# Draining TensorE before its signals, and linear attention in plain fp32 on the two row halves of the array

## The diff under test

In the expert loop, the routing, the linear attention and the last stage, the signal that a group of TensorE instructions raises moves from the last instruction to a drain behind it. In the linear attention the value products become pairs, one for each token parity, each from 64 rows of the array into a PSUM bank of its own, for two heads at a time. The split into high and low parts goes; the projection is one plain fp32 product of 8 accumulating steps, its weights in zero-padded blocks, and the transposes back become products with two stacked identities. PSUM banks are laid out anew, and the weights are loaded in the matching layout.

```diff
@@ route_tensor, tensor, stage_out: every signal of a group, for example
                 for s in range(4):
                     ins = pe.transpose(ps[:, j % 2, s * P:(s + 1) * P], self.xb[:, j % 4, s], K["ident"][:])
-                ins.then_inc(self.turned, 1)
+                pe.drain().then_inc(self.turned, 1)
...
-                    ins.then_inc(done, 1)
+                    pe.drain().then_inc(done, 1)
...
-                ins.then_inc(self.down, 1)
+                pe.drain().then_inc(self.down, 1)
@@ stage_linear, TensorE
-                    pe.matmul(ps[:, n % 2, :], wv[:, h].rearrange("p a c -> p (a c)"),
-                              xT[:, BC * (k % KP):BC * (k % KP + 1)].rearrange("p b n -> p (b n)"), start=True, stop=True
-                              ).then_inc(v_mm, 1)
+                    for par in range(2):
+                        rows = slice(par * C, (par + 1) * C)
+                        pe.matmul(ps[:, n % 2 * 2 + par, :], wraw[rows, 1, h].rearrange("p a c -> p (a c)"),
+                                  xT[rows, BC * (k % KP):BC * (k % KP + 1)].rearrange("p b n -> p (b n)"),
+                                  start=True, stop=True)
+                    pe.drain().then_inc(v_mm, 2)
...
-                    for part, v in enumerate((vh, vl)):
-                        v = v[:, k % 2].rearrange("p h n -> p (h n)")
-                        ins = pe.matmul(ps[:, 3 + 2 * (k % 2) + half, :], pw[:, jj].rearrange("p a c -> p (a c)"),
-                                        v[:, half * 2048 + jj:(half + 1) * 2048:4],
-                                        start=(jj == 0 and part == 0), stop=(jj == 3 and part == 1))
-                    if jj == 3:
-                        ins.then_inc(o_mm, 1)
+                    ins = pe.matmul(ps[:, 4 + k % 2, :], pwb[:, step].rearrange("p a c -> p (a c)"),
+                                    vg[:, k % 2, par].rearrange("p h n -> p (h n)")[:, jj:HP * BC * P:4],
+                                    start=(step == 0), stop=(step == H3 - 1))
+                    if step == H3 - 1:
+                        pe.drain().then_inc(o_mm, 1)
...
-                        if k >= 1:
-                            pe.wait_ge(t_ev, 2 * k)
-                    ins = pe.transpose(ps[:, (7, 2)[b // 2], step % 4 * P:(step % 4 + 1) * P],
-                                       oT[:, k % 2, b, par].rearrange("p h m -> p (h m)"), K["ident"][:])
+                        if k >= 2:
+                            pe.wait_ge(t_ev, 2 * (k - 1))
+                    ins = pe.matmul(ps[:, 6 + k % 2, step * C:(step + 1) * C],
+                                    oT[:, k % 2, b, par].rearrange("p a h m -> p (a h m)"), twin[:], start=True, stop=True)
@@ stage_linear, ScalarE and VectorE
-                    act.copy(vh[:, k % 2, h], vg[:, n % 4]).then_inc(vh_done, 1)
...
-                    dve.tensor_tensor(vl[:, n // H3 % 2, n % H3], vg[:, n % 4], vh[:, n // H3 % 2, n % H3].bitcast(F32),
-                                      ALU.subtract).then_inc(vl_done, 1)
```

More of the change, by code:

```diff
@@ L789, in _ @@
                                  ).then_inc(loaded, 16)
-                load_linear(sp, A, LW, later, (zeroed, 3))
+                load_linear(sp, A, LW, later)
             @block.gpsimd
@@ L795, in _ @@
                 pool.memset(wbd[:], 0.0).then_inc(zeroed, 1)
-                pool.memset(LW["pbias"][:], 0.0).then_inc(zeroed, 1)
                 ln.pool(pool)
@@ L1056, in route_tensor @@
                                        self.HL[part][:, (4 * k + u) % TH].rearrange("p a c -> p (a c)"), K["ident"][:])
-                ins.then_inc(self.tr_mm, 1)
+                pe.drain().then_inc(self.tr_mm, 1)
             pe.wait_ge(self.gw_split, 2)
@@ L1064, in route_tensor @@
                 if t % 4 == 3:
-                    ins.then_inc(self.lg_mm, 1)
+                    pe.drain().then_inc(self.lg_mm, 1)
         between()
@@ L1070, in route_tensor @@
         pe.matmul(ps[:, 6, :], K["upper"][:], m, start=True, stop=True)
-        pe.matmul(ps[:, 7, :], K["ones"][:], m, start=True, stop=True).then_inc(self.ranked, 1)
+        pe.matmul(ps[:, 7, :], K["ones"][:], m, start=True, stop=True)
+        pe.drain().then_inc(self.ranked, 1)
         pe.wait_ge(self.slotted, 2 * part + 2)
@@ L1408, in _, with load_linear @@
                         mix.combine(dve, then, part)
-def load_linear(sp, A, LW, loaded, zeroed):
+def load_linear(sp, A, LW, loaded):
+    weights = A["L3_attn_qkv_w"].rearrange("c (s a h d) -> s a c h d", s=2, a=2, d=C)
+    bias = A["L3_attn_qkv_b"].rearrange("(s a h d) -> s a d h", s=2, a=2, d=C)
     for k in range(2):
         rows = slice(k * C, (k + 1) * C)
[L1416 to L1419, removed]
+        for s in range(2):
+            for a in range(2):
+                sp.dma_start(LW["wraw"][rows, s, :, a, :], weights[s, a]).then_inc(loaded, 16)
+        sp.dma_start(LW["bq"][rows], bias[0, k], allow_slow_non_contiguous=True).then_inc(loaded, 16)
+        sp.dma_start(LW["bv"][rows], bias[1, k], allow_slow_non_contiguous=True).then_inc(loaded, 16)
         sp.dma_start(LW["lb"][rows], A["L3_attn_lunchbox"]).then_inc(loaded, 16)
[L1421 to L1424, removed]
+        sp.dma_start(LW["praw"][rows], A["L3_attn_proj_w"].rearrange("(j d) o -> d j o", d=C)).then_inc(loaded, 16)
+        sp.dma_start(LW["pbias"][rows], A["L3_attn_proj_b"].rearrange("(o a) -> o a", a=1)).then_inc(loaded, 16)
+    sp.wait_ge(loaded, 16 * 18)
 def stage_linear(nc, sem, A, K, X, WR, weights_in, LW, mix, mix_next):
@@ L1437, in stage_linear @@
     BP = B // PARTS
+    HP = H3 // 2
     with ExitStack() as st:
@@ L1444, in stage_linear @@
         sx = sb("sx", [P, B])
-        wv = sb("wv", [P, H3, 2, C])
-        wq = sb("wq", [P, H3, 2, C])
-        pw = sb("pw", [P, 4, 2, C], F32R)
+        pwb = sb("pwb", [P, H3, 2, C])
+        twin = sb("twin", [P, C])
         wraw, praw, pbias, bq, bv, lb = (LW[n] for n in ("wraw", "praw", "pbias", "bq", "bv", "lb"))
         ls = sb("ls", [P, 1])
[L1450 to L1454, removed]
+        gain = sb("gain", [P, HP, B])
+        vg = sb("vg", [P, 2, 2, HP, BC * P])
+        rxs = sb("rxs", [P, 5, BC * P], F32R)
+        oT = sb("oT", [P, 2, BC, 2, 2, HP, 16])
         own_v, normed, w_ready = (sem("l_" + n) for n in ("ov", "nm", "wr"))
         xt_mm, xt_ev, g_mm, sx_ready = (sem("l_" + n) for n in ("xm", "xe", "gm", "sx"))
-        v_mm, v_ev, vh_done, vl_done, o_mm, o_ev, t_mm, t_ev = (
-            sem("l_" + n) for n in ("vm", "ve", "vh", "vl", "om", "oe", "tm", "te"))
+        v_mm, v_ev, o_mm, o_ev, t_mm, t_ev = (sem("l_" + n) for n in ("vm", "ve", "om", "oe", "tm", "te"))
         def out(g):
@@ L1474, in lend @@
             return t[:, a * TH * E:(a + 1) * TH * E].rearrange("p (x y) -> p x y", x=b)
-        vgf, oTf = vg[:].rearrange("p k n -> p (k n)"), oT[:].rearrange("p g b a h m -> p (g b a h m)")
-        mix_next.routing_room(st, "l", range(1), ps[:], sq=ln.sq, xs=vh[:, 0, 0:4],
+        vgf = vg[:].rearrange("p k a h n -> p (k a h n)")
+        mix_next.routing_room(st, "l", range(1), ps[:], sq=ln.sq, xs=rxs[:, 0:4],
                               **{name: lend(vgf, k, TH) for k, name in enumerate(("lg", "key", "one1"))},
-                              **{name: lend(oTf, k, E) for k, name in enumerate(("cum", "off"))},
-                              tot=vh[:, 0, 4].rearrange("p (e t) -> p e t", e=E),
+                              **{name: lend(vgf, k + 3, E) for k, name in enumerate(("cum", "off"))},
+                              tot=rxs[:, 4].rearrange("p (e t) -> p e t", e=E),
                               xm=xn[:].rearrange("p b a c -> p (b a c)").rearrange("p (q a c) -> p q a c", a=2, c=2 * C))
@@ L1502, in channel_major @@
                                            xn[:, (4 * k + u) % BP].rearrange("p a c -> p (a c)"), K["ident"][:])
-                    ins.then_inc(xt_mm, 1)
+                    pe.drain().then_inc(xt_mm, 1)
                 def sums(part):
@@ L1508, in sums @@
                     pe.wait_ge(sx_ready, part + 1)
-                    for h in range(H3):
-                        ins = pe.matmul(ps[:, 2, h * BP:(h + 1) * BP], wq[:, h].rearrange("p a c -> p (a c)"),
+                    for h in range(HP):
+                        ins = pe.matmul(ps[:, 7, h * BP:(h + 1) * BP], wraw[:, 0, h].rearrange("p a c -> p (a c)"),
                                         sx[:, part * BP:(part + 1) * BP], start=True, stop=True)
-                    ins.then_inc(g_mm, 1)
@@ L1514, in value @@
-                def value(n):
-                    k, h = n // H3, n % H3
+                    pe.drain().then_inc(g_mm, 1)
+                def value(k, h):
+                    n = k * HP + h
                     if n >= 2:
-                        pe.wait_ge(v_ev, n - 1)
-                    if k % KP == 0 and h < 2:
+                        pe.wait_ge(v_ev, 2 * (n - 1))
+                    if k % KP == 0 and h == 0:
```

(102 more changed lines are left out.)

## The program it belongs to

```python
def _L3_attn_ref(x, qkv_w, qkv_b, lunchbox, proj_w, proj_b):   # x: (32, 256, 64) after a layer norm
    scale = max(D, Rr) ** (-0.5)
    h = x @ qkv_w + qkv_b
    h = jnp.transpose(h, (0, 2, 1)).reshape(Bsz, 2, Hh, D, Nseq)
    q, v = (h[:, 0], h[:, 1])
    attn = jnp.einsum('bhdn,dr->bhrd', q, lunchbox) * scale
    res = jnp.einsum('bhrd,bhdn->bhnd', attn, v)
    out = res.reshape(Bsz, Nseq, Hh * D) @ proj_w + proj_b
    return out

def _L3_ffn_ref(x, gate_w, gate_b, w1, w2, w3):                # L2 has the same form
    logits = jnp.einsum('bsd,de->bse', x, gate_w) + gate_b
    probs = jax.nn.softmax(logits, axis=-1)
    top_probs, top_idx = jax.lax.top_k(probs, 2)
    ...
    h1 = jnp.einsum('bsd,edh->bseh', x, w1)
    h2 = jnp.einsum('bsd,edh->bseh', x, w2)
    hidden = jax.nn.silu(h1) * h2
    expert_out = jnp.einsum('bseh,eho->bseo', hidden, w3)
    return jnp.einsum('bseo,bse->bso', expert_out, dispatch)
```

## The kernel as it stood

| | |
|---|---|
| time, median of 3 runs | 1083.3 us |
| profiled execution, its time | 1085.6 us |
| its span | 1083.8 us |
| TensorE products, busy | 598.8 us (55%) |
| VectorE, busy | 699.6 us (65%) |
| ScalarE, busy | 406.4 us (37%) |
| GpSimd, busy | 593.8 us (55%) |
| mean granted TensorE clock, as a share of full speed | 0.745 |

### Profiler output for the unedited kernel

One profiled execution on the slowest core, in us unless ns is written; L12 is line 12 of the kernel. 1 busy time (PEld: TensorE's weight loads), 2 busy tenths in 40 slices (PEclk: granted clock), 3 DMA queues, 4 the chain that ended last, 5 costly groups with the idle time before them and its releaser, 6 DMA issues. The chain is left out here.

```text
span 1083.8 us, 12320 instructions
## 1 busy us (share of the span) xinstructions
PE 598.8 (55%) x3397; PEld 489.2 (45%) x3397; DVE 699.6 (65%) x1125; ACT 406.4 (37%) x688; POOL 593.8 (55%) x559
## 2 busy tenths in 40 slices
PE   3887936050502885876299551996238765882000
PEld 3786934040402774875234241443227765782000
DVE  6376773959430885779776599664468964885111
ACT  1363233032201774765243231332317754771000
POOL 0143422404777777776577301777007777775774
PEclk9998966555555997898599755898558986995555
DMA  4004950002113896785711000111116976872211
GB/s 113 6 2 65 361 163 1 1 1 71 52 50 112 262 295 208 235 239 149 115 24 25 12 1 7 49 48 51 49 39 211 293 230 182 254 229 61 51 35 38
DMA packets 126199, 118.91 MB, mean 110 GB/s; under 512 B 24917, under 2 KB 111525, under 8 KB 126147
## 3 DMA queue, kind: packets, MB, share of 16 engines
q1 hardware_dynamic: 56104, 54.93, 16.7%
q10 hardware_dynamic: 53659, 38.16, 12.1%
q0 software_dynamic: 16384, 25.20, 8.6%
HBM read 42.73 MB, written 44.04 MB: 80 GB/s over the span
## 5 line engine op out<-in xcount | busy, mean ns | idle before, releaser
L1029 POOL DMA_INDIRECT blocks_x<-L_ffnmhl,L_ffnslot x192 | 198.6, 1034 | 162.6 <-DVE L_ffnslot L1282 104.7
L1041 POOL DMA_INDIRECT gy_last<-blocks_y,L_ffnslot x128 | 129.9, 1015 | 56.2 <-issue 38.4
L1041 POOL DMA_INDIRECT L_ffngy<-blocks_y,L_ffnslot x128 | 131.9, 1031 | 39.0 <-issue 39.0
L1082 PE MATMUL L_ffnps<-ident,L_ffnxb 128*128 128x128 f32 x384 | 67.5, 306 | 125.0 <-DMA L_ffnxb<-blocks_x 115.4
L1098 PE MATMUL L_ffnps<-L_ffnxt,L_ffnwr 128*128 128x256 f32 x768 | 124.1, 309 | 2.7 <-ACT L_ffngate L1167 2.4
L1298 DVE TENSOR_TENSOR L_ffnwr<-L_ffnwb,L_ffnwr 128x640 fp32r<-128x640 f32 x96 | 78.8, 822 | 68.5 <-ACT L_ffnwr L1151 67.7
L1029 POOL DMA_INDIRECT blocks_x<-L_ffnlhl,L_ffnslot x64 | 66.8, 1044 | 83.0 <-DVE L_ffnslot L1282 63.8
L1151 ACT CAST L_ffnwr<-L_ffnwb 128x640 fp32r<-128x640 f32 x96 | 69.9, 728 | 110.4 <-issue 83.6
L1098 PEld LDWEIGHTS L_ffnps<-L_ffnxt,L_ffnwr 128*128 128x128 f32 x768 | 106.9, 207 | 3.8 <-issue 2.8
L1082 PEld LDWEIGHTS L_ffnps<-ident,L_ffnxb 128*128 128x128 f32 x384 | 45.7, 154 | 135.2 <-issue 105.0
L1109 PE MATMUL L_ffnps<-L_ffnwr,L_ffnhlo 128*128 128x128 f32 x384 | 94.9, 284 | 0.0
(11 more groups left out here) (293 smaller groups left out, 1376.1 us busy)
## 6 DMA issues: line engine op xcount, KB each, us to landing
L_ffnwb<-WR SPq DMA_DIRECT2D x192, 160.0 KB
L_ffnxb<-blocks_x ACTq DMA_DIRECT2D x96, 256.0 KB
blocks_x<-zeros SPq DMA_DIRECT2D x2, 6144.0 KB, 29.9
blocks_y<-L_ffnyb ACTq DMA_DIRECT2D x96, 128.0 KB
WR<-in_L_ffn_w SPq DMA_DIRECT2D x10, 512.0 KB, 10.2
blocks_x<-L_ffnmhl,L_ffnslot POOLq DMA_INDIRECT x192, 2.2
Xc<-in_x SPq DMA_DIRECT2D x4, 512.0 KB, 7.4
L_ffngy<-blocks_y,L_ffnslot POOLq DMA_INDIRECT x128
```

Source lines behind the costliest of these rows:

```text
L1029: pool.indirect_dma_start(self.XD[part], bass.IndirectOffsetOnAxis(self.slot[:, part, k, t:t + 1], 0), self.HL[part][:, t].rearrange("p a ...
L1041: pool.indirect_dma_start(self.GY[part][:, k, t], None, self.YD[part], bass.IndirectOffsetOnAxis(self.slot[:, part, k, t:t + 1], 0)).then_ ...
L1082: ins = pe.transpose(ps[:, j % 2, s * P:(s + 1) * P], self.xb[:, j % 4, s], K["ident"][:])
```

## On the chip

Change in run time: +29.6%.

The changed kernel takes 1400.9 us (median of 10 runs, 1399.2 to 1404.0) against 1080.7 us for the kernel before (median of 10 runs): 1.296 times as long, 95% interval 1.2935 to 1.2987. The profiled execution has a span of 1397.5 us, where before it had 1083.8, and a mean granted TensorE clock of 0.614 after 0.745.

The account below looks back on a forecast made before the run. The prediction took TensorE to pace the linear attention, and DMA slack to absorb most drain cost in the expert loop: 1083.3 - 12 (linear attention) + 9 (drains) - 2 (shorter sums and set-up) is 1078 us, range 1058 to 1100.

Parts of the forecast that it names:

- The linear attention gains 12 us, counted once: Linear attention: a part of the batch takes 61 us instead of about 74, 12 us less, counted for one part only.
- The failing term: Linear attention: one plain fp32 projection product of 512 columns takes about 0.85 us, no longer than the pair's 0.96.
- The first part of the batch: Linear attention: lead-in, chunks and tail of a part, now about 74 us, were estimated at 61 us.
- The value products: Linear attention: half-array value products overlap partly, so four pairs take some 5 us where eight took 6.8.
- What is gained in the second part waits for the scatter: Linear attention, second part: GpSimd scatters back to back to the stage's end, 29 in 40 us, so gains there wait.
- A drain takes an overlap of 0.25 us away, up to three times a unit: Expert loop: up products start 0.25 us before transposes end; a drain removes that, on some 2.3 us of TensorE work.
- The slack in waiting for loads absorbs most of it, 9 us in all: Expert loop: TensorE's 1.10 us load wait per 3.52 us unit hides most drain cost; 0.2 us a unit, about 9 us.
- Only the 48 units of the second parts lie on the path: Expert loop: of the 96 units, only the second parts' 48 add to the time, at 0.2 us each.
- Sum of 1078 us, and 1095 us on the other side: Whole kernel: 1078 us predicted; strongest opposite case 1095 us, 24 us lost in the expert loop against 12 gained.
- The worst case of 3.6 us a unit: Expert loop: with full drain costs TensorE paces all 48 units at 3.6 us, losing 24 us.
- 0.35 us a drain: Expert loop, opposite case: each of the four drains in a unit costs a full 0.35 us.

## Afterwards

### Why the prediction was wrong

The main cause is the drains in the expert loop, through TensorE's clock. A drain here is an instruction put behind a group of TensorE's, which raises the group's signal in place of the last of them. The kernel before with only those four drains per unit took 1367.0 us against 1082.1 us, 285 of the 320 us; the changed kernel with only those four signals put back took 1119.4 us. In the kernel before, TensorE ran through a unit of transposes, up and down products with the groups overlapping, and the granted clock was 0.90 over the first loop and 0.84 over the second, mostly 1.00 with shorter stretches at 0.50. With four drains it stood empty for 0.23 us or more behind most groups, and the clock stayed at 0.50 throughout both loops; a unit went from 3.2 to 3.3 us on average to 6.2 us.

That it is the clock, two runs show. With one drain per unit the clock stayed at 0.90 and 0.86 over the two loops and the kernel took 1087.6 us, so the loss is not a fixed amount for each drain. With all four drains and each group of instructions issued twice, the clock rose to 0.87 to 1.00 in the loops and the kernel took 1379.9 us, about the time of the same drains with half the work. Why the clock stays low is open in one point: no run tells whether the number of the stops or their sum brings it down. One stop of 1.10 us ahead of a unit did not, as the kernel before had it at a clock of 1.00.

How the 285 us divide can be estimated. With double work at the upper clock a unit took 6.33 us. In the kernel before a unit with no load to wait for followed the one ahead by 2.27 us, so about 1.7 us of the 6.33 are the drains'. A unit with single work at that clock would then take about 2.3 + 1.7 = 4.0 us, against 3.2 to 3.3 before and 6.2 measured: about 0.8 us of a unit's loss is the drains' own time beyond what the waits for loads could hide, and about 2.2 us is the clock. That split is worked out, not measured.

The steps of the prediction, one by one:

- *The linear attention gains 12 us, counted once.* Wrong: it lost 37 us (1119.4 us without the loop's drains, against 1082.1). The failing term was the projection, put at about 0.85 us a product, no longer than the fp32r pair it replaces (0.96 us). It took 1.86 us from its start to the next product's, because each row is read at every fourth element: with the stride taken away it took 0.96 us, and the kernel 1075.3 us, 0.6% less than before. The first part of the batch, forecast at 61 us after some 74, took 95 us with the stride and 65 without (first value product to last addition to X). The value products came as forecast: four pairs were put at some 5 us, and a pair took 1.22 us from its start to that of the projection behind it.
- *What is gained in the second part waits for the scatter.* Not tested by a gain with the stride in place: the second part became longer than the scatter (last addition at 796.3 us, last scatter at 776.0 us with the loop's drains out). Without the stride it held: the last addition came at 739.0 us and the last scatter at 747.0.
- *A drain takes an overlap of 0.25 us away, up to three times a unit.* Right as a mechanism, too small as a size: the overlap went and 0.23 to 0.41 us of idle time came on top, behind the transposes, the up and the down products; between the two groups of up products the idle time is too short to be listed.
- *The slack in waiting for loads absorbs most of it, 9 us in all.* This is the step that failed most. It priced idle time at an unchanged clock. The clock was 0.50 throughout, eight up products took 2.49 us instead of 1.19 and four transposes 1.09 instead of 0.63, and the slack of 1.10 us was gone many times over; TensorE then paced the loop, with the DMA engines busy 0.49 of the time in a window of the second loop, after 0.71 over that loop before.
- *Only the 48 units of the second parts lie on the path.* Wrong once units took 6.4 us: the first part's units outlasted the scatter of the second part, and the gathers of the first parts waited 148.3 us in two waits.
- *Sum of 1078 us, and 1095 us on the other side.* Both took the clock as given. The worst case of 3.6 us a unit was too mild by some 2.6 us, and for half of the units only. Its 24 us do not follow from it either: 48 units at 3.6 us, against the 3.52 us that were read from the trace, make about 4 us. Its 0.35 us a drain was the author's assumption and was not read from a row; the estimate above gives about 1.7 us for four, some 0.4 us each.

### What to carry to other kernels

Drains between short groups of products are to be priced twice: by the idle time, and by what all the work around them costs if the clock falls. Here four in a unit cost about 0.8 us a unit by the first and about 2.2 us by the second (estimates), with the clock at 0.50 after 0.90 and 0.84. Look at the granted clock of the stretch and ask whether the change lets TensorE run on as it did; a wait of 1.10 us for a load did not cover this. And look at how a product's moving operand lies: reading every fourth element made 1.86 us out of 0.96 here. Before plain fp32 replaces a pair of fp32r products, look for a row that reads plain fp32 with the same stride. The plain fp32 value products of the kernel before (0.8 to 0.85 us each), by which the projection was priced, read neighbouring elements.

### What the runs showed of the hardware

- Windows that lie within one stretch read a granted clock of 1.00 or of 0.50 (1.00 from 920 to 940 us before, 0.50 from 1000 to 1290 us after), and no window read more than 1.00; the means, 0.745 before and 0.614 after, mix the two.
- The kernel before issues 64 plain fp32 value products, and its trace has 128 matrix instructions for them (L1521); its 128 fp32r projection products have 128 (L1534). After the change the 64 plain fp32 projection products have 128 (L1535).
- Twice the TensorE work cost 12.9 us of 1367 us where it brought the clock from 0.50 up to between 0.87 and 1.00.
- A plain fp32 product of 512 columns took about 0.93 us an instruction reading every fourth element and about 0.48 us reading neighbours, both at a clock of 1.00. The fp32r instruction with the same stride took about 0.48 us before, where 512 neighbouring columns in fp32r, going by the up products of the expert loop, would take about 0.26 us (an estimate).
- Two value products on separate row halves, four instructions of 64 rows and 512 columns, took 1.13 us together, hardly more than one product of 128 rows (1.02 us).
